# Order of the first period and a hand-over by two batches in a GNN, LSTM and attention kernel

## The diff under test

In the first period the items `n.2`, `n.3`, `n.5`, `n.7` of B (the second half of its norm) stand ahead of the `bias` items, and the first items of A's norm stand ahead of `bias.2`. In the first period the normalization of each half signals after its first two batches as well (`two_done`), and each `U` item begins with two batches on that signal and waits for the end of the half in its middle. The rest of `START` has another order and other turns; `bias.4`, `split.3` and `split.4` stand later. In `END`, `U.0` of A stands four items earlier.

```diff
 START = {
     "A": """...
-        n.0 n.1 n.4 n.6 n.2 n.8 n.3 n.5 n.7 U.0 n.9 H.0 U.1 M.0 H.1 R.0 load.0+1 n.0+1 M.1 r.0 R.1 r.1 n.1+1 g.0
+        n.0 n.1 n.4 n.6 n.2 n.8 n.3 n.5 U.0 n.7 n.9 H.0 U.1 M.0 H.1 R.0 M.1 r.0 R.1 load.0+1 g.0 r.1 o.0 i.0 g.1
...
     "B": """...
-        n.0 n.1 n.4 n.6 n.8 bias.0 bias.2 n.2 n.3 n.5 U.0 n.7 n.9 bias.1 bias.4 H.0 bias.3 U.1 M.0 H.1 split.1
-        split.2 R.0 r.0 M.1 split.3 load.0+1 g.0 n.0+1 R.1 o.0 i.0 n.1+1 r.1 n.2+1 t.0 n.3+1 g.1 w.0 n.4+1 h.0
+        n.0 n.1 n.4 n.6 n.8 n.2 n.3 n.5 n.7 bias.0 U.0 n.9 bias.2 bias.1 H.0 U.1 M.0 H.1 split.1 bias.3 R.0 r.0
+        M.1 split.2 load.0+1 g.0 n.0+1 R.1 i.0 t.0 r.1 o.0 n.1+1 g.1 n.4+1 n.6+1 w.0 h.0 n.8+1 i.1 t.1 l.0 o.1
...
-START_TURNS = ("BBBBBBBBBBABBAABABABABBBAABBBBABBABBBBBBABBBBBBABBBBBBAABBBBABABBBAAABBBBABBABBBBBBBBBABAABBBABBABBA"
+START_TURNS = ("BBBBBBBBBBABBAABBBBAAAABBABBBBABBBABBBABBBBBABBABBBBBBABBABBBBABBABBBABBBABBBBBBBABABBBABBBABBAABBABBAA"
...
@@ -336,6 +336,7 @@
             S.lowered = sem("lowered_" + c)
             S.shared = sem("shared_" + c)
             S.top_ready = sem("top_ready_" + c)
+            S.two_done = sem("two_done_" + c)
             S.leaky_ready = sem("leaky_ready_" + c)
             S.exp_ready = sem("exp_ready_" + c)
             S.inverse_ready = sem("inverse_ready_" + c)
@@ -445,9 +446,11 @@
             def block(name, j=None):
                 return S.block[name, split(name)[1] if j is None else j, g]
 
-            def by_four(b, lhs, rhs):
+            def by_four(b, lhs, rhs, middle=None):
                 take(pe, S, b)
                 for n in range(BB):
+                    if n == BB // 2 and middle:
+                        pe.wait_ge(*middle)
                     c = (k * BB + n) * P
                     last = mm(S.ps[b.bank][:, n * P:(n + 1) * P], lhs[:, c:c + P], rhs,
                               start=(n == 0), stop=True, skip_group_check=True)
@@ -466,6 +469,10 @@
                     if S is A:
                         pe.wait_ge(M_bias_ready, 1)
                         pe.wait_ge(W_ext_ready, 1)
+                if g == 0:
+                    pe.wait_ge(S.two_done, k + 1)
+                    by_four(block(item), S.hn, adjT_sb, (S.norm[0].done, k + 1))
+                    return
                 pe.wait_ge(S.norm[0].done, 2 * g + k + 1)
                 by_four(block(item), S.hn, adjT_sb)
             elif kind == "H":
@@ -605,6 +612,8 @@
                     c = slice(b * P, (b + 1) * P)
                     last = nc.scalar.activation(N.y[:, c], N.x[:, c], ACT.Relu, bias=N.shift[:, b:b + 1],
                                                 scale=N.rstd[:, b:b + 1])
+                    if g == 0 and N is S.norm[0] and b == h * BB + 1:
+                        last.then_inc(S.two_done, 1)
                 last.then_inc(N.done, 1)
 
         def act_item(act, S, g, item):
```

More of the change, by code:

```diff
@@ L69 @@
 START = {
[L70 to L75, removed]
@@ L76 @@
-    "B": """n.0 n.1 n.4 n.6 n.8 bias.0 bias.2 n.2 n.3 n.5 U.0 n.7 n.9 bias.1 bias.4 H.0 bias.3 U.1 M.0 H.1 split.1
-        split.2 R.0 r.0 M.1 split.3 load.0+1 g.0 n.0+1 R.1 o.0 i.0 n.1+1 r.1 n.2+1 t.0 n.3+1 g.1 w.0 n.4+1 h.0
[L78 to L85, removed]
+    "A": """n.0 n.1 n.4 n.6 n.2 n.8 n.3 n.5 U.0 n.7 n.9 H.0 U.1 M.0 H.1 R.0 M.1 r.0 R.1 load.0+1 g.0 r.1 o.0 i.0 g.1
+        i.1 n.0+1 t.0 w.0 o.1 t.1 h.0 w.1 h.1 l.0 l.1 n.1+1 n.2+1 g.2 i.2 o.2 t.2 w.2 h.2 l.2 x.3 g.3 n.4+1 q.3
+        f.3 i.3 c.3 t.3 o.3 w.3 h.3 l.3 g.4 i.4 t.4 n.6+1 n.3+1 o.4 n.5+1 w.4 n.8+1 h.4 l.4 x.5 g.5 o.5 q.5 i.5
+        f.5 c.5 t.5 w.5 h.5 x.6 l.5 n.7+1 n.9+1 g.6 q.6 f.6 o.6 i.6 c.6 t.6 w.6 h.6 l.6 g.7 i.7 o.7 t.7 w.7 h.7
+        l.7 x.8 g.8 load.0+2 o.8 q.8 f.8 x.9 i.8 c.8 t.8 w.8 h.8 l.8 g.9 f.9 q.9 i.9 c.9 o.9 t.9 w.9 h.9 x.10
+        l.9 q.10 g.10 o.10 f.10 i.10 c.10 t.10 w.10 T.0 T.1 res.0+1""".split(),
@@ new lines @@
+    "B": """n.0 n.1 n.4 n.6 n.8 n.2 n.3 n.5 n.7 bias.0 U.0 n.9 bias.2 bias.1 H.0 U.1 M.0 H.1 split.1 bias.3 R.0 r.0
+        M.1 split.2 load.0+1 g.0 n.0+1 R.1 i.0 t.0 r.1 o.0 n.1+1 g.1 n.4+1 n.6+1 w.0 h.0 n.8+1 i.1 t.1 l.0 o.1
+        n.2+1 w.1 h.1 l.1 n.3+1 n.5+1 U.0+1 split.3 g.2 i.2 o.2 n.7+1 t.2 w.2 h.2 l.2 x.3 split.4 n.9+1 g.3 q.3
+        o.3 f.3 i.3 c.3 t.3 w.3 h.3 U.1+1 l.3 g.4 i.4 o.4 t.4 H.0+1 w.4 x.5 h.4 l.4 q.5 g.5 i.5 f.5 c.5 load.0+2
+        o.5 t.5 w.5 x.6 h.5 l.5 bias.4 g.6 f.6 q.6 o.6 i.6 c.6 t.6 w.6 h.6 l.6 H.1+1 g.7 i.7 t.7 M.0+1 o.7 M.1+1
+        w.7 h.7 l.7 x.8 g.8 q.8 o.8 i.8 f.8 c.8 t.8 w.8 x.9 h.8 l.8 g.9 q.9 f.9 i.9 c.9 t.9 o.9 w.9 x.10 h.9 l.9
+        g.10 q.10 f.10 i.10 c.10 o.10 t.10 R.0+1 w.10 r.0+1 T.0 T.1 res.0+1 o.0+1 m.0 g.0+1 R.1+1 m.1 i.0+1
+        r.1+1 t.0+1 m.4 w.0+1 g.1+1 h.0+1 i.1+1 o.1+1 t.1+1 m.6 m.8 w.1+1 h.1+1 l.0+1 l.1+1 V.0 m.2 m.3 g.2+1
+        m.5 o.2+1 i.2+1 m.7 x.3+1 t.2+1 w.2+1 m.9 h.2+1 l.2+1 g.3+1 f.3+1 q.3+1 i.3+1 c.3+1 o.3+1 W.0 t.3+1
+        w.3+1 V.1 h.3+1 l.3+1 W.1 g.4+1 i.4+1 W.2 o.4+1 t.4+1 turn.0 rows.0 w.4+1 x.5+1""".split(),
@@ L106 @@
 END = {
-    "A": """m.0-1 m.1-1 m.4-1 m.6-1 U.0 m.2-1 m.3-1 U.1 m.5-1 m.8-1 H.0 H.1 m.7-1 M.0 M.1 m.9-1 V.0-1 R.0 r.0 R.1
+    "A": """U.0 m.0-1 m.1-1 m.4-1 m.6-1 m.2-1 m.3-1 U.1 m.5-1 m.8-1 H.0 H.1 m.7-1 M.0 M.1 m.9-1 V.0-1 R.0 r.0 R.1
         r.1 g.0 W.0-1 i.0 V.1-1 o.0 t.0 g.1 W.1-1 w.0 W.2-1 i.1 t.1 h.0 turn.0-1 o.1 rows.0-1 w.1 h.1 l.0 l.1
@@ L122 @@
 }
-START_TURNS = ("BBBBBBBBBBABBAABABABABBBAABBBBABBABBBBBBABBBBBBABBBBBBAABBBBABABBBAAABBBBABBABBBBBBBBBABAABBBABBABBA"
-               "BBABABABBBBABBBAABAAAABBBBBBABBBBAAAABBBAAABABBBABAABAABBAABBBBBBBBAABAAAABBBBBBAABBABBBAAAAAABBAABB"
-               "BBBBABABBBAABABAABAABBABAABBABABABAAAABABBAABBABBBBABABBBBBABABBAABAABABABBBBBBAABABBBBAABAABBAAABAA"
-               "ABBABBAAABBABBAABBABABABABAAABBABBBBAABBBA")
+START_TURNS = ("BBBBBBBBBBABBAABBBBAAAABBABBBBABBBABBBABBBBBABBABBBBBBABBABBBBBABBABBBABBBABBBBBBBABABBBABBAABBABBAA"
+               "ABABBBBABBBABABBAAAABBBBABABBABBBABAAABBABABBBBBAAABABABBABABBBBBABABBBBABAABBBAABBABAAABBAAAAAABBAB"
+               "BBBBAABBBBBBAAAABAAABBAAABBBAABBABAAABABBAABABBABBBBBBAABBABABBBBAABAAABABBAABBBBBBBAABAAAABBBBABABA"
+               "ABAABBABAABBABBAABBAAABBAABAABABBBAABBBABB")
 LOOP_TURNS = ("ABBABAAAAABBBABABBBABBABABBBAAAABBABBBBBBBABBAABAABBBABBBABABBABBBAAAABBBBBBAAAAAABBABABBBABBBAAAABB"
@@ L130 @@
               "BAAAAABBABABBAAABABA")
-END_TURNS = ("BAABAABAAAAABBAAAABAABABAABAABBABBBBAAAAAABBBAAAAAAAAABBBAAAAABBBBBAAAABBBBAAABBABABBBAABAAAAABBABAB"
+END_TURNS = ("BAAABAABAAAABBAAAABAABABAABAABBABBBBAAAAAABBBAAAAAAAAABBBAAAAABBBBBAAAABBBBAAABBABABBBAABAAAAABBABAB"
              "BABABBABAAAABAAAAAABAABBBAAABBABAABAAAAAABABBABAABBBABAABBAABBBAAABABBABBAAAABAAAABABAAABBAAABABABAA"
```

## What the kernel has to compute

```python
h = jnp.maximum(_layernorm(x, axis=-1), 0.0)
# layer 0
h = relu(einsum('ts,bsh->bth', adj, h @ Wg0 + bg0))
h = relu(einsum('ts,bsh->bth', adj, h @ Wg1 + bg1))
for p in range(1, 5):
    nw = T // p
    wins = h[:, :nw * p, :].reshape(B * nw, p, H)
    last = lstm_last(Wih[p-1], Whh[p-1], bih[p-1], bhh[p-1], wins)
    h = h.at[:, arange(nw) * p + (p - 1), :].set(last)
x = x + h
# layer 1
h = jnp.maximum(_layernorm(x, axis=-1), 0.0)
Wh = h @ W
e = leaky_relu((Wh @ a1)[:, :, None] + (Wh @ a2)[:, None, :])
x = x + softmax(where(adj == 0, -inf, e)) @ Wh
```

## Baseline

| | |
|---|---|
| median of 3 runs | 724.38 us (722.91 to 726.2) |
| the profiled execution's own time | 724.18 us |
| its span | 722.3 us |
| TensorE busy | 705.0 us, 98% |
| VectorE busy | 648.3 us, 90% |
| ScalarE busy | 596.6 us, 83% |
| GpSimd busy | 144.3 us, 20% |

### Its profile

How to read it: one execution, slowest core, us unless ns; L and a number is a source line. 1 busy time by engine, 2 the same in 40 slices (tenths; PEclk the granted TensorE clock), 3 DMA queues, 4 the chain that set the end, 5 groups by cost and what they waited for, 6 DMA issues and landing times.

```text
span 722.3 us, 13930 instructions
## 1 busy us (share of the span) xinstructions
PE 705.0 (98%) x4674; PEld 639.7 (89%) x4674; DVE 648.3 (90%) x1908; ACT 596.6 (83%) x1345; POOL 144.3 (20%) x248
## 2 busy tenths in 40 slices
PE   6999999999999999999999999999999999999976
PEld 4888989999998999999899898999999898998965
DVE  4988888999898998989899898998989899888998
ACT  4876896997979789796988969898797978997754
POOL 2102011123140321405113141213214021121020
PEclk9999999999999999999999999999999999999999
DMA  8110104222553325614444234622256341464112
GB/s 251 53 30 1 35 24 119 60 64 56 146 147 88 79 47 151 138 59 89 116 136 78 80 63 117 176 60 71 49 147 154 81 89 33 133 145 102 60 30 59
DMA packets 88967, 65.26 MB, mean 90 GB/s; under 512 B 4800, under 2 KB 83008, under 8 KB 88896
## 3 DMA queue, kind: packets, MB, share of 16 engines
q1 hardware_dynamic: 84432, 49.20, 24.1%
q0 software_dynamic: 4032, 14.68, 11.4%
q10 hardware_dynamic: 432, 0.48, 0.3%
HBM read 41.11 MB, written 8.56 MB: 69 GB/s over the span
## 4 chain that ended last, share of the span: by engine, by line
PE 90%; DVE 6%; ACT 2%; DMA 1%; issue 1%; SPq 0%; DVEq 0%
PE ps_b L513 7%; PE ps_b L525 7%; PE ps_b L514 7%; PE ps_a L525 7%; PE ps_a L513 7%; PE ps_a L514 7%; PE ps_a L452 4%; PE ps_b L452 4%; PE ps_b L538 4%; PE ps_a L538 4%; PE ps_b L539 4%; PE ps_b L546 4%; PE ps_a L546 4%; PE ps_a L539 4%; PE ps_a L485 2%; PE ps_b L485 2%
## 5 line engine op out<-in xcount | busy, mean ns | idle before, releaser
L637 ACT ACTIVATE gates_a<-ps_a,bias 128x256 f32<-128x256 f32 (+2 forms) x312 | 157.3, 565 | 33.1 <-PE ps_a L546 24.3
L637 ACT ACTIVATE gates_b<-ps_b,bias 128x256 f32<-128x256 f32 (+2 forms) x312 | 158.8, 566 | 20.0 <-PE ps_b L546 16.7
L513 PE MATMUL ps_a<-h_hi_a,W_hi 128*128 128x256 f32 (+2 forms) x312 | 106.7, 355 | 0.0
L513 PE MATMUL ps_b<-h_hi_b,W_hi 128*128 128x256 f32 (+2 forms) x312 | 104.2, 346 | 1.1 <-DVE xo_b L862 0.5
L514 PE MATMUL ps_b<-h_hi_b,W_lo 128*128 128x256 f32 (+2 forms) x312 | 99.0, 329 | 0.0
L514 PE MATMUL ps_a<-h_hi_a,W_lo 128*128 128x256 f32 (+2 forms) x312 | 98.4, 328 | 0.0
L525 PE MATMUL ps_b<-h_lo_b,W_hi 128*128 128x256 f32 (+2 forms) x312 | 73.0, 329 | 0.0
L525 PE MATMUL ps_a<-h_lo_a,W_hi 128*128 128x256 f32 (+2 forms) x312 | 72.8, 329 | 0.0
L538 PE MATMUL ps_b<-t_hi_b,W_hi 128*128 128x256 f32 (+2 forms) x192 | 65.8, 349 | 0.0
L513 PEld LDWEIGHTS ps_a<-h_hi_a,W_hi 128*128 128x128 f32 x312 | 58.9, 189 | 7.2 <-issue 2.1
L513 PEld LDWEIGHTS ps_b<-h_hi_b,W_hi 128*128 128x128 f32 x312 | 58.9, 189 | 6.9 <-ACT gates_b L637 0.9
(11 more groups left out here) (179 smaller groups left out, 1835.5 us busy)
## 6 DMA issues: line engine op xcount, KB each, us to landing
x_res_b<-in_x SPq DMA_DIRECT2D x8, 512.0 KB, 7.4
x_res_a<-in_x SPq DMA_DIRECT2D x8, 512.0 KB, 5.6
x_norm_b<-in_x SPq DMA_DIRECT2D x7, 512.0 KB, 6.3
x_norm_a<-in_x SPq DMA_DIRECT2D x7, 512.0 KB, 4.2
hn_b<-maskT SPq DMA_DIRECT2D x7, 512.0 KB, 3.5
hT_b<-mask SPq DMA_DIRECT2D x7, 512.0 KB, 3.7
hT_b<-score_rows POOLq DMA_DIRECT2D x7, 512.0 KB, 5.3
hn_b<-score_rows POOLq DMA_DIRECT2D x7, 512.0 KB, 5.1
```

The source lines that it names most:

```text
L513: mm(ps, W_hi[:, p - 1, 0, c], x_hi, start=True, stop=False)
L637: nc.scalar.activation(S.gate[scratch(k)][:, gate, 0:w], S.ps[b.bank][:, 0:w], ACT.Tanh, bias=bias[:, c:c + 1], scale=1.0 if gate == G els ...
```

## Measured

Change in run time: -0.33%.

| | before | after |
|---|---|---|
| median | 724.7 us (722.7 to 726.2, 11 runs) | 721.74 us (720.98 to 722.63, 11 runs) |
| ratio, 95% interval | | 0.9967 (0.9955 to 0.9978) |
| profiled execution, its span | 724.18 us, 722.3 us | 722.51 us, 720.6 us |
| TensorE busy | 705.0 us | 706.5 us |
| VectorE busy | 648.3 us | 649.4 us |

What follows compares the result with a forecast made beforehand. TensorE was taken to bound the kernel, with gains only ahead of about 20 us: 724.4 - 2.4 = 722.0 us, or 720.4 with up to 1.6 more from a full clock; predicted 721.0 us, range 718.5 to 723.8.

Steps and rivals of the forecast that it cites:

- What bounds it: Whole program: TensorE sets the time, busy 586.72 of 588 us from 102 to 690; gains only ahead of about 20 us.
- The second half 2.4 us earlier: B's second half at the start: its normalization ends at about 11.3 us instead of 13.63, saving 2.4 us.
- Handing on by twos inside those 2.4 us: First products at the start: begin about 0.8 us earlier by twos, already inside the 2.4 us, so nothing added.
- The clock: TensorE's half-clock slices, about 3.2 us long: full speed after a shorter pause gives up to 1.6 us; slightly likelier than not.
- Once won, it shifts everything behind it: From the start onward: idle or half-speed TensorE time won ahead of about 20 us moves all later work earlier.
- the rest of the new order is neutral: Remaining reordering, in a stretch where TensorE is full: claimed to neither gain nor lose time.
- The number: Whole kernel: forecast time 721.0 us, range 718.5 to 723.8 us.
- The sum with the full clock: Whole kernel: 2.4 us saved plus up to 1.6 us from TensorE staying at full speed, giving 720.4 us.
- the sum without the clock: Whole kernel: 724.4 - 2.4 = 722.0 us if TensorE's clock still falls.

## Afterwards

### Why the prediction was right, and which step of it missed

**The main cause.** The kernel is 0.33% faster because the layer norm of the second half of B's first group no longer stands behind the work that waits for the late weights: with its four items moved up in the old order, and of the rest only the item that needs the late weights moved back, the kernel took 721.23 us, ratio 0.9967 (0.9956 to 0.9978) to the kernel before, the same as the whole change (0.9967). The first of the moved statistics went from 9.01 to 6.79 us, and the product that waited for them from 13.77 to 10.97 us in the changed kernel. With the shorter pause of TensorE its clock did not fall either, which by itself gave 0.8 us in the old order (below).

**What bounds it: right.** The prediction said that only time ahead of about 20 us could be won. TensorE is full from 24 us to the last period in the kernel before, so only what is idle or slow ahead of that could be won. The changed kernel's lead is nearly the same from 84 to 690 us (2.53 and 2.35 us).

**The second half 2.4 us earlier: nearly.** The prediction put its normalization at 9.6 to 11.3 us; it ran from 9.86 to 11.50, 2.1 us earlier than before.

**Handing on by twos inside those 2.4 us: put too small, and still worth nothing in the time.** The prediction added nothing for it. By twos, the product of the second half starts in the middle of its normalization, at 10.97 us, and the first LSTM product comes 0.99 us earlier than without. But without twos the changed kernel took 721.77 us, with them 721.74: VectorE's wait for a load, told below, was 1.63 us with them and 0.70 us without.

**The clock: right in kind, too large in size.** The prediction held it slightly likelier than not that the clock stays at full speed and gave that up to 1.6 us. It did stay: granted clock 1.00 from 14 to 18 us, where it had been 0.59. Of the two levels that is 2.4 GHz throughout, where TensorE had fallen to 1.2 GHz (0.50 from 14.75 to 18 us) after standing idle from 11.58 to 13.77 us. Two filler products in that pause (their result is never read), in the old order, kept it at 1.00 too; the way from the second half's product to the first LSTM product shrank from 6.98 to 5.65 us, 1.33 us, and the time fell by 0.8 us (ratio 0.9989, 0.9980 to 0.9998). One reason that it fell by less: seven of the 16 executions of the kernel before in that comparison had a mean clock of at least 0.998 and took only 722.70 to 723.41 us. The Trainium skill says in "TensorE: Matmul & The Clock Gate", Part 1, that "the default state is throttled, and activity releases the throttle"; the fillers agree with it, since work without any use held the full clock here.

**"Once won, it shifts everything behind it": this step missed.** 4.05 us were won by the first LSTM product: 2.80 by the earlier start of the second half's product and 1.25 by the shorter way from there (5.73 instead of 6.98 us). Of these 2.53 were left at 84 us, at VectorE's first addition of the residual. From 21 to 36 us TensorE was full in the kernel before (14.98 of 15 us), but in the changed kernel it was not (13.66 us). VectorE had a date that the change did not move, as the statistics of B's next group wait for a load. In the kernel before the load was issued at 13.65 us, landed 6.8 us later, at 20.45, and was wanted at 23.10. In the changed kernel it was issued at 11.54, took 9.0 us, and again landed at 20.5; VectorE stood before it for 1.63 us, with all its later work behind it. A lead of more than 23.10 - 20.52 = 2.58 us could not pass. With the 1 MB of residual loads issued behind this load instead of ahead of it, and nothing else changed, it landed after 5.1 us, the wait was gone, the lead was 4.25 us at that addition and the kernel took 719.93 us, ratio 0.9949 (0.9930 to 0.9968). So the loss was the load's, not the new order's. That the rest of the new order is neutral, as predicted, holds for the time only: with the moves of the main cause alone the first LSTM product comes at 18.18 us, with the whole change at 16.70, and what lies between is lost at the load. The order of the loads is no gain of its own: in the kernel with those moves alone, where VectorE comes to the load after it has landed, the same edit left the time at 721.47 us (721.23 without). In the six kernels here that kept the residual loads ahead of it, this load was issued between 11.54 and 13.74 us and landed between 19.5 and 20.6 us; with the residuals behind it, in the changed kernel, it landed 3.9 us earlier. The Trainium skill, in "DMA: Bandwidth & Descriptors", section "Queues, rings and completion order", says that each DMA engine consumes the descriptors of a queue in ring order; the traces agree with it.

**The number.** 721.0 us were predicted, 721.74 measured. The sum with the full clock, 720.4 us, corresponds to the 4.0 us of lead that were indeed won; that the measured time lies nearer to the sum without the clock, 722.0 us, is due to the load and not to the clock. So the range held for a reason that the prediction did not have.

### What to carry to other kernels

In a queue that an engine works off in order, work that needs no late input belongs ahead of work that waits for one; such a move at the start of a kernel with a full engine keeps its worth to the end, up to the first transfer that does not move with it. So after the sum of what is won, look up the slack of the next few loads (when they land, when they are first wanted): the smallest slack caps the gain, here at 2.6 of 4.1 us. Order the loads by when they are first used; the residuals here were first used at 84 us and stood ahead of a load wanted at 19.

### What the runs showed of the hardware that was not expected

Issuing a transfer earlier did not make it land earlier while other loads stood ahead of it in the queue: issued at 13.65 us it took 6.8 us, at 11.54 us 9.0 us. The issue itself took the SyncE queue 4.14 us in the second case and 0.38 us with the residual loads behind it, where the issue of the second residual load took 2.55 us instead.

Filler products for the clock must fit the pause that they fill: four of them, 3.60 us, pushed the work behind them by 1.16 us and ate what the full clock gave (ratio 1.0010, 0.9998 to 1.0023); two, 1.88 us, fitted the pause.
